# Reordering the first loads' warm-up, the joint between two phases and the tail of a fused scan and gated-FFN kernel

**Profile.** How to read it: one execution, slowest core, us unless ns; L and a number is a source line. 1 busy time by engine, 2 the same in 40 slices (tenths; PEclk the granted TensorE clock), 3 DMA queues, 4 the chain that set the end, 5 groups by cost and what they waited for, 6 DMA issues and landing times.

```text
span 1132.7 us, 16980 instructions; the slowest of 8 cores (1130.6 to 1132.7 us)
## 1 busy us (share of the span) xinstructions
PE 1099.4 (97%) x5136; PEld 503.7 (44%) x5136; DVE 746.5 (66%) x1071; ACT 409.2 (36%) x628; POOL 370.3 (33%) x359
## 2 busy tenths in 40 slices
PE   7999999989899999999999999999999999999994
PEld 3444455544344444444444444444444444444442
DVE  4535568968876666855667568875676666755466
ACT  4422677766323223222232223441323223222116
POOL 0000001343734453255424443345334552353000
PEclk9999999999999999999999999999999999999997
DMA  8933157568561233213431864663431233214004
GB/s 272 282 134 112 71 153 186 118 222 210 140 112 17 40 56 58 40 17 56 56 56 24 215 135 72 150 170 56 57 56 14 43 56 57 37 20 75 1 1 149
DMA packets 36136, 107.53 MB, mean 95 GB/s; under 512 B 3536, under 2 KB 10704, under 8 KB 35920
## 3 DMA queue, kind: packets, MB, share of 16 engines
q0 software_dynamic: 10368, 37.75, 22.7%
q1 hardware_dynamic: 25536, 68.43, 19.2%
q10 hardware_dynamic: 144, 0.26, 0.1%
HBM read 120.06 MB, written 24.12 MB: 127 GB/s over the span
## 4 chain that ended last, share of the span: by engine, by line
PE 92%; ACT 3%; issue 2%; DVE 2%; DMA 0%; ACTq 0%; DVEq 0%
PE pp L438 49%; PE pp L354 23%; PE pp L249 13%; PE pp L282 3%; PE pp L314 2%; PE pp L376 1%; PE pp L298 1%; ACT junk L751 1%; ACT acc L762 0%; DMA wlb_f<-wlb 0%; ACT rowu L523 0%; DVE sg L950 0%; DVE acc L992 0%; ACT b L531 0%; ACT h_hi L662 0%
## 5 line engine op out<-in xcount | busy, mean ns | idle before, releaser
L992 DVE SCALAR_TENSOR_TENSOR acc<-pp,acc 128x512 f32<-128x512 f32 x324 | 219.0, 686 | 147.1 <-PE pp L354 140.0
L438 PE MATMUL pp<-x_hi,wg_o 128*128 128x512 f16 x672 | 254.7, 379 | 5.1 <-ACT sg L624 4.3
L438 PE MATMUL pp<-x_hi,wu_o 128*128 128x512 f16 x672 | 254.7, 379 | 0.0
L438 PE MATMUL pp<-x_lo,wu_o 128*128 128x512 bf16 x672 | 254.7, 379 | 0.0
L438 PE MATMUL pp<-x_lo,wg_o 128*128 128x512 bf16 x672 | 254.7, 379 | 0.0
L354 PE MATMUL pp<-wd_o,h_hi 128*128 128x512 f16 x616 | 233.4, 379 | 4.2 <-DVE acc L992 4.1
L354 PE MATMUL pp<-wd_o,h_lo 128*128 128x512 f16 x616 | 233.4, 379 | 0.0
L1189 POOL DMA_DIRECT2D wg_o<-wg x24 | 13.9, 579 | 407.9 <-PE pp L438 228.1
L624 ACT COPY sg<-pp 128x512 f32<-128x512 f32 x72 | 41.9, 583 | 219.4 <-PE pp L438 219.4
L1206 POOL TENSOR_TENSOR wg_o<-wg_o 128x512 f16<-128x512 f16 x24 | 28.0, 1166 | 241.2 <-DMA wu_o<-wu 185.3
L438 PEld LDWEIGHTS pp<-x_hi,wg_o 128*128 128x128 f16 x672 | 65.7, 98 | 84.9 <-issue 6.5
(11 more groups left out here) (130 smaller groups left out, 1398.4 us busy)
## 6 DMA issues: line engine op xcount, KB each, us to landing
ut<-u_t SPq DMA_DIRECT2D x28, 512.0 KB, 6.8
wg_o<-wg POOLq DMA_DIRECT2D x24, 512.0 KB, 6.3
wu_o<-wu POOLq DMA_DIRECT2D x24, 512.0 KB, 9.7
wd_o<-wd POOLq DMA_DIRECT2D x24, 512.0 KB, 12.2
acc<-x_s SPq DMA_DIRECT2D x16, 512.0 KB, 6.8
rows<-u_r SPq DMA_DIRECT2D x8, 512.0 KB, 8.9
x_s<-rows SPq DMA_DIRECT2D x8, 512.0 KB, 3.3
out<-acc SPq DMA_DIRECT2D x8, 512.0 KB, 5.8
```

The costliest lines, as they stand in the source:

```text
L438: ins = e.matmul(two(bank(bk)), wt[:, w], xmov(lo, xi, dc), start=(i == 0 and k in (0, 1, 3)), stop=(i == 7 and k in (3, 5, 6)), skip_grou ...
L992: e.scalar_tensor_tensor(out=a, in0=bank(bk), scalar=OF, in1=a, op0=OP.mult, op1=OP.add).then_inc(dve_e, 1)
```

**Old kernel.**

| what | value |
|---|---|
| time, median of 3 runs | 1135.17 us (1134.95 to 1135.29) |
| the profiled execution: its own time, its span | 1134.23 us, 1132.7 us |
| TensorE busy | 1099.4 us (97%) |
| VectorE, ScalarE, GpSimd busy | 746.5, 409.2, 370.3 us |
| chain that ended last, by engine | PE 92%, ACT 3%, issue 2%, DVE 2% |
| last matmul starts | 1117.52 us |
| the last two stores are issued on SyncE from | 1127.81 us |

**Reference program.**

```python
lam = sigmoid(einsum('btd,nd->btn', u, Wl) + bl);  Bu = einsum('btd,nd->btn', u, Wb)
h[t] = lam[t] * h[t-1] + Bu[t]                       # over 4096 positions, N = 256
y = einsum('btn,dn->btd', H, Wc) + u * Dp
x = layernorm(u + y)                                 # D = 1024, no gain or bias
gate = x @ (w_gate/127).T;  up = x @ (w_up/127).T    # integer weights, HIDDEN = 3072
out = layernorm(x + (silu(gate) * up) @ (w_down/127).T)
```

**Change tried.** The start: GpSimd first clears the tile `junk`, on which TensorE then runs 14 matmuls into a bank that nothing reads, and ScalarE a one-column sigmoid; the last of the eight chunks of the first projection is done bank by bank, so that each bank is signalled on its own. The joint: the norm of tile 3 (`norm1(3, b)`), its copies out of PSUM and its last two transposes come later in the lists of ScalarE and TensorE, two chain copies come earlier, and one VectorE operation on 2,048 columns (`xl_t(3, 1)`) is cut into four, one in each of four steps. The tail: the down products of step 22 come one step of `s` earlier, four products of step 23 come ahead of its last gate/up product, and the last norm's columns are split anew: 512 to GpSimd, 256 each to ScalarE and VectorE.

```diff
-DL = (0, 0, 0, 0, 0, 0, 0, 0, 0, 3, 3, 3, 3, 4)
+DL = (0, 0, 0, 0, 0, 0, 0, 0, 0, 4, 4, 4, 4, 0)
+PB = (3, 0, 2, 1, 3, 0, 2, 1)
 # TensorE
+            e.wait_ge(g_warm, 1)
+            for _ in range(14):
+                e.matmul(bank(7), junk[:, 0:P], junk[:, 0:512], start=True, stop=True)
-            for dc in range(DC):
+            for dc in range(DC - 1):
...
+            for c in range(4):
+                row = (0, 2, 1, 3)[c]
+                for m, (wt, uu) in enumerate([(wlb_hi, u_hi), (wlb_lo, u_hi), (wlb_hi, u_lo)]):
+                    ins = e.matmul(bank(c), wt[:, dc * 512 + row * P:dc * 512 + (row + 1) * P],
+                                   uu[0][:, dc * 512:(dc + 1) * 512], start=False, stop=(m == 2))
+                ins.then_inc(pe_p, 1)
...
-                    if n == 0 and s in (10, 11, 12, 13):
-                        tr(3, s - 10, 2 + s % 2)
+                    if n == 0 and s in (12, 13):
+                        tr(3, s - 12, 2 + s % 2)
+                    if n == 1 and s in (0, 1):
+                        tr(3, s + 2, 2 + s % 2)
...
+                        if s == 12:
+                            down_end(0, 4)
+            down_end(4, 16)
 # ScalarE
+            e.wait_ge(g_warm, 1)
+            e.activation(out=sd[:, 0:1], in_=junk[:, 0:1], func=AF.Sigmoid, bias=0.0, scale=1.0)
...
-                if n:
+                if n and n != 2:
                     hid_hi(n - 1, 5)
                 chain_copy(n, 0, 0, sg[0])
+                if n == 1:
+                    b_copy(3, 2, 2)
                 chain_copy(n, 1, 1, su[0])
+                if n == 2:
+                    hid_hi(n - 1, 5)
...
+                chain_copy(n, 2, 0, sg[1])
                 if n == 0:
                     var(3, 2)
-                chain_copy(n, 2, 0, sg[1])
+                chain_copy(n, 3, 1, su[1])
                 if n == 0:
                     var(3, 3)
-                chain_copy(n, 3, 1, su[1])
-                if n == 0:
                     sqrt1(3)
-                    norm1(3, 0)
-                    norm1(3, 1)
...
                 chain_copy(n, 4, 0, sg[2])
                 if n:
                     hid_hi(n, 0)
                 else:
-                    norm1(3, 2)
-                    norm1(3, 3)
+                    norm1(3, 0)
                 chain_copy(n, 5, 1, su[2])
                 if n == 0:
+                    for b in range(1, 4):
+                        norm1(3, b)
...
-                a = acc[acc_of(1, i)][:, 0:512]      # half2
+                a = acc[acc_of(1, i)][:, 0:256]
 # VectorE
-                a = acc[acc_of(1, i)][:, 512:1024]   # finish2
+                a = acc[acc_of(1, i)][:, 256:512]
...
-                            xl_t(3, n - 1)
+                        if s == 4 and n == 1:
+                            xl_t(3, 0)
+                        if s in (4, 5, 6, 7) and n == 2:
+                            xl_t_part(3, 1, s - 4)
...
+                        if s == 12:
+                            add_pair(0)
+                            add_pair(1)
+                            finish2(0)
...
-            for tb in range(8):
+            mult(n, 3)
+            hid_lo(n, 5)
+            for tb in range(2, 8):
                 add_pair(tb)
-                if tb == 0:
-                    mult(n, 3)
-                    hid_lo(n, 5)
-                else:
-                    finish2(tb - 1)
+                finish2(tb - 1)
             finish2(7)
 # GpSimd
+            e.memset(junk, 0.0).then_inc(g_warm, 1)
...
-            e.wait_ge(dve_xl, 24)
+            e.wait_ge(dve_nm, 8)
             weight_sums(1)
...
+            for tb in range(8):
+                i = 2 * (tb % 4) + tb // 4
+                a = acc[acc_of(1, i)][:, 512:1024]
+                e.wait_ge(dve_nm2, 4 + 2 * (tb + 1))
+                e.tensor_scalar(out=a, in0=a, scalar1=rs2[:, tb:tb + 1], scalar2=nm2[:, tb:tb + 1],
+                                op0=OP.mult, op1=OP.add).then_inc(pool_o, 1)
```

More of the change, by code:

```diff
@@ L173, in sem @@
             return E(nc.semaphore(name))
-        g_init = sem("g_init")
+        g_init, g_warm = sem("g_init"), sem("g_warm")
         ld_w = [sem(f"ld_w{k}") for k in range(8)]
@@ L205, in build_nc @@
             sem("dve_st2"), sem("act_sd2"), sem("dve_nm2"), sem("act_o"))
-        act_v2, dve_o = sem("act_v2"), sem("dve_o")
+        act_v2, dve_o, pool_o = sem("act_v2"), sem("dve_o"), sem("pool_o")
         st_o = [sem(f"st_o{k}") for k in range(9)]
@@ L315, in _ @@
                                        uu[0][:, dc * 512:(dc + 1) * 512],
-                                       start=(dc == 0 and m == 0), stop=(dc == DC - 1 and m == 2))
-                        if dc == DC - 1 and m == 2:
-                            ins.then_inc(pe_p, 1)
+                                       start=(dc == 0 and m == 0), stop=False)
+            dc = DC - 1
+            e.wait_ge(act_wh, DC)
+            e.wait_ge(act_uh, DC)
+            e.wait_ge(dve_wl, DC)
+            e.wait_ge(dve_ul, DC)
+            for c in range(4):
[4 more added lines that the diff above has]
+                ins.then_inc(pe_p, 1)
             for g in range(1, NT):
@@ L380, in down_last, with down_end @@
                 ins.then_inc(pe_dn, 1)
+            def down_end(i0, i1):
+                n = 2 * NQ - 1
+                v = tiles_of(n - 1)
+                for i in range(i0, i1):
+                    tb, dh = divmod(i, 2)
+                    if tb == 0:
+                        e.wait_ge(dve_e, v - 3 + dh)
+                    elif tb == 1:
+                        if dh == 0:
+                            e.wait_ge(act_g, 4 * n + 3)
+                        else:
+                            e.wait_ge(dve_m, 4 * n + 3)
+                    elif tb == 2:
+                        e.wait_ge(dve_e, v - 1 + dh)
+                    elif tb == 3:
+                        e.wait_ge(dve_c, 6 * n + 5 + dh)
+                    else:
+                        e.wait_ge(dve_e, v + 2 * (tb - 3))
+                    down_last(n, i, 2 * PB[tb] + dh)
             di = 0
@@ L677, in _ @@
                     xh_b(2, 0)
-                if n:
+                if n and n != 2:
                     hid_hi(n - 1, 5)
                 chain_copy(n, 0, 0, sg[0])
+                if n == 1:
+                    b_copy(3, 2, 2)
                 chain_copy(n, 1, 1, su[0])
+                if n == 2:
+                    hid_hi(n - 1, 5)
                 if n and n - 1 < NS:
                     hid_hi(n - 1, 6)
+                if n == 1:
+                    b_copy(3, 3, 3)
                 if n == 0:
@@ L721, in _ @@
                 else:
-                    norm1(3, 2)
-                    norm1(3, 3)
+                    norm1(3, 0)
                 chain_copy(n, 5, 1, su[2])
                 if n == 0:
+                    for b in range(1, 4):
+                        norm1(3, b)
                     silu(n, 0)
                 silu(n, 1)
-                if n == 0:
-                    b_copy(3, 0, 2)
                 silu(n, 2)
@@ L732, in _ @@
                     hid_hi(n, 0)
-                    b_copy(3, 1, 3)
                 hid_hi(n, 1)
                 if n == 0:
-                    b_copy(3, 2, 2)
+                    b_copy(3, 0, 2)
                 hid_hi(n, 2)
                 if n == 0:
-                    b_copy(3, 3, 3)
+                    b_copy(3, 1, 3)
                 if n < NS:
@@ L743, in _ @@
                 silu(n, 3)
-            hid_hi(2 * NQ - 1, 5)
             def var2(tb):
@@ L768, in _ @@
                     half2(tb - 1)
+                else:
+                    hid_hi(2 * NQ - 1, 5)
             half2(7)
             e.wait_ge(act_o, 16)
+            e.wait_ge(dve_o, 8)
             a = acc_of(1, 7)
@@ L858, in xl_b, with xl_t_part @@
                                     op=OP.subtract).then_inc(dve_xl, 1)
+            def xl_t_part(t, piece, k):
+                e.wait_ge(act_xh, 4 * (2 * t + piece + 1))
+                c = slice(k * 512, (k + 1) * 512)
+                ins = e.tensor_tensor(out=xt_ops(t, piece, True)[:, c], in0=tt[:, c],
+                                      in1=xt_ops(t, piece, False)[:, c], op=OP.subtract)
+                if k == 3:
+                    ins.then_inc(dve_xl, 1)
             def xl_t(t, piece):
@@ L1037, in norm2, with add_pair, finish2 @@
                     scalar=-1.0, in1=rs2[:, c], op0=OP.mult, op1=OP.mult).then_inc(dve_nm2, 1)
+            def add_pair(tb):
+                half, b = divmod(tb, 4)
+                i = 2 * b + half
+                v = tiles_of(2 * NQ - 2) + 2 * tb + 2
+                e.wait_ge(pe_dn, v)
+                e.wait_ge(dve_e, max(last[1, half, b, 0], last[1, half, b, 1]))
+                a = acc[acc_of(1, i)]
+                e.scalar_tensor_tensor(out=a, in0=pp[PB[tb]][:, :], scalar=OF, in1=a,
+                                       op0=OP.mult, op1=OP.add,
```

(39 more changed lines are left out.)

**Outcome.** About level: a run takes 0.16% more time than it did.

The changed kernel takes 1136.37 us (median of 20 runs) where the kernel before takes 1134.84 (20 runs); the ratio is 1.0016, with a 95% interval of 1.0009 to 1.0022. It is 1.5 to 2 us slower, and 7.7 us faster had been forecast. The ratio leaves out executions in which cores ran at a lower clock throughout; the kernel before had three such among its 20.

A forecast was written before the change was run, and what follows sets the result against it. TensorE was taken to bound all but the ends, busy for 1099.4 of 1132.7 us. Start 2.7, joint 4 and tail 1 us sum to 7.7 us, so 1127.5 us, between 1124.0 and 1131.5.

The forecast's parts named there:

- The start: First twelve matmuls: TensorE at work before the data and an earlier table load were to save 2.7 us.
- The joint: Three stretches with TensorE idle for 8.4 us in all: reordered copies and a cut VectorE operation were to win 4 us.
- Its work stays: VectorE in the joint, busy for 32.13 of 35 us: cutting its long operation lets adds between, its work unchanged.
- The tail's arithmetic: Last norms: ScalarE's smaller share saves some 0.2 us per block, first pair about 2 us earlier; 1 us counted after costs.
- The end of the program: After the last norms: the prediction gave no term for GpSimd's closing drain; its sum stopped at the tail's 1 us.
- The way to the other side: Tail and joint: GpSimd and VectorE conflicts lose 8 us, new waits eat the joint's 4; about 1140.5 us; slower 0.07.

**Why the prediction was wrong.**

The main cause of the outcome is two moves of GpSimd's work whose costs the prediction left out. The wait ahead of GpSimd's sums for one step was moved, so that they ran beside VectorE's products: 3.1 us. And GpSimd was given norms up to the end of the program, so that its closing drain ended last: 2.2 us. The changed kernel ran at a ratio of 1.0016 to the kernel before; with the old wait in front of the sums put back it ran at 0.9980, with GpSimd relieved of the last two blocks' norms at 0.9984, and with both at 0.9964, 4.1 us faster than the kernel before. Times below without another note are means of the eight cores in one profiled execution of each kernel, and "behind the joint" is ScalarE's third copy of finished products out of PSUM in step 1 of the second phase.

- **The start, put down at 2.7 us: right, a little large.** The step was that TensorE, kept at work before the data come, runs its first twelve matmuls at the later pace, and that the table load moves out of the way. The first four took 1.02 us for 1.87. The first copy of the second phase came 2.0 us earlier, and the start alone made the kernel 2.0 us faster (ratio 0.9982).

- **The joint, put down at 4 us: wrong; the first of three steps that failed.** The prediction took TensorE's idle time in three neighbouring stretches, 8.4 us on one core, and counted about half of it as won, because a copy out of PSUM, for which TensorE waits, now stands ahead of two norms of ScalarE, and a long operation of VectorE is cut into four. In the first stretch this came true: with the sums put early again TensorE was idle there for 0.1 us instead of 3.1. But 2.4 us came back in the second stretch (4.6 for 2.2), where VectorE was busy for 31.6 of 35 us (core 5), and some 1 us was left: idle time of 6.8 us for 7.7 over the three, and a lead of 3.0 us behind the joint, of which the start had brought 2.0 to 2.2. Of what came back, 1.1 us show between the copies of step 1, where the change put two copies of 1.0 us (6.6 us from the first to the third copy for 5.5). The idle times were added as if each could be won by itself; no run took the reordering apart further.

- **"Its work stays": wrong, and the larger loss of the joint.** The prediction said that VectorE's work in the joint stays the same. The operations did, their time did not: the prediction left out one line of the diff, the wait ahead of GpSimd's sums for step 1. With it the sums ran until 258.8 us instead of 254.3 (core 5), while VectorE's products came 3.4 us earlier, from 250.6 us on; operations of VectorE with both inputs in SBUF took up to 1.6 us in place of 0.69. With this wait alone put back the kernel was 3.1 us earlier behind the joint (267.6 for 270.6 us): as changed, it had cancelled what the start and the joint bring together to within 0.1 us. Put alone into the kernel before, this wait cost a ratio of 1.0016. The Trainium skill has this in SBUF — State Buffer, section "SBUF: two separate sides": VectorE operations "with two SBUF inputs (only against a GpSimd op that reads SBUF)" share a port pair that one of the two engines holds for a whole instruction. The trace agrees: with both inputs in SBUF up to 1.6 us, with one in PSUM 0.68 us beside the same sums.

- **The tail's arithmetic, put down at 1 us: right.** The step was that a quarter of the columns on ScalarE in place of a half saves 0.2 us per block and that the first pair comes earlier, against a last gate/up add that waits and GpSimd's own time. ScalarE's share took 586 ns for 802, the last blocks came every 2.0 us for 2.2, and GpSimd's share took 886 ns, where 1.17 us had been taken from its sums (core 5). SyncE was done with the stores 0.9 us earlier (0.8 of it from the tail). TensorE waited 1.4 us for its last operand on core 5; what this cost no run shows.

- **The end of the program: left out; the third step that failed.** The prediction ended the sum with the last block's norm and store. GpSimd's closing drain ends 6.0 us after its last operation (last norm done at 1127.2 us, drain at 1133.1, core 5). Before, GpSimd's last work lay some 95 us ahead of the end and its drain was hidden; now the drain ended 2.2 us after SyncE was done (1133.1 and 1130.9). One clearing of a single column, put late into GpSimd's list in the kernel before, made it slower by a ratio of 1.0027.

- **The way to the other side that was named** (GpSimd's norm and VectorE's operations on the same accumulators hold each other up by 1.17 us in each of eight blocks) did not happen. VectorE's 256 columns took 0.41 us in seven of the eight blocks and 0.79 in one (core 5). Its second half, that the delayed copies of the joint open new waits, holds for 1.1 us.

The sum as measured, in us: start -2.0, joint in itself -1.0, sums held late +3.1, which leaves about 0; tail -0.8, drain +2.2. That is +1.5 by these rounded terms; the profiled spans grew by 1.3 (1132.0 to 1133.3).

**What to carry to other kernels.**

When a change moves or delays the work of an engine that is off the critical path, ask which operations of its neighbour it will now run beside: here twelve small sums of GpSimd, which ended 4.5 us later while VectorE started 3.4 us earlier, took back 3.1 us, all that the start and the reordering had brought. Idle time of TensorE that a reordering removes in one stretch can come back in the next: here 3.0 us went and 2.4 came back. So do not add up idle times; follow the chain to the first operation after the joint, and compare the two traces there. Busy time of an engine need not be work either: in this trace a part of VectorE's is time beside GpSimd's sums. Before giving GpSimd work at the very end of a program, look for its closing drain in the trace. Here it ended 6.0 us after GpSimd's last operation, and the stores of SyncE hid it only when that operation lay further ahead of their end: the first six of eight blocks were free, and the last two cost more than they saved.

**What the runs showed of the hardware.**

- GpSimd's DRAIN at the end of the program is long: it ended 6.0 us after the last of the eight norms (6.92 us in all) and lasted 6.06 us around one clearing of a column that took 0.09 us. Those of SyncE, ScalarE and VectorE lasted 0.007, 0.11 and 0.43 us beside it. With six blocks it lasted 6.92 us too. Behind the last load that GpSimd issues, in the kernel before, it lasted 12.7 us in all. The Trainium skill, in VectorE: DVE Perf Modes, section "The DRAIN you can't avoid", tells of boilerplate drains of some 12 ns on all five engines, which the runtime puts before and after a kernel. The drains here stand at the program's own closing line, one for each engine, and that figure does not hold for them: SyncE's took 7 ns, GpSimd's 6 us and more, and the measurement decides. What GpSimd does in these 6 us no run here shows.
- Beside GpSimd's sums, VectorE's operations with both inputs in SBUF took up to 1.6 us for 0.69, and those with one input in PSUM 0.67 to 0.68 us, as they do alone. GpSimd's sums were lengthened too, from 1.16 to 1.42 and 1.60 us.
- After TensorE had been idle for 4.89 us (core 7 of the kernel with the new start alone, at 304 us), its granted clock was 0.64 on average over the next 7 us: the lower of its two levels, 1.2 GHz, for most of them, then 2.4 GHz again.
